# Behind an expert loop: two attention groups at a time, another order of the steps that follow, and constants built earlier

## What was changed

The buffers of the attention (`qs`, `G`, `prob`, `pts` and the small ones) get two sets, taken by odd and even groups, and group 2 uses the four PSUM banks `mo` that the loop has left. Behind the loop the steps of groups 1 and 2 alternate. Scale, mix, silu, residual and statistics of a group stand earlier and are interleaved with the attention and with the projection of earlier groups; the copies of q, k, v and gate are single steps. The transpositions of the normed tiles of all groups share one bank (`xb1`) and wait for the copy of the group before; the projections go to the other banks. The score maxima and exponentials of group 0 move from the loop to ahead of it. The constants `zero`, `identb`, `onerow` and `same_slot` and the zero fill of `rows` move on GpSimd from behind the gathers of the loop to ahead of them; the three selections on `rows` stay behind them.

The diff, cut to its core, with the indentation shortened:

```diff
-ATTEND_AT = ((-6, -6, -3, -1, 1, 3),)
...
-qs, G, prob, pts = r("qs", [P, 2, SEQ]), r("G", [P, 2, TPB, D]), r("prob", [P, 2, TPB, SEQ]), r("pts", [P, 2, TPB, SEQ])
-mz, cs, t1, nb, rs, ri = (r(n, [P, 2, TPB]) for n in ("mz", "cs", "t1", "nb", "rs", "ri"))
+set_of = lambda buf, g: buf[:, 2 * (g % 2):2 * (g % 2) + 2]
+qs2, G2, prob2, pts2 = r("qs", [P, 4, SEQ]), r("G", [P, 4, TPB, D]), r("prob", [P, 4, TPB, SEQ]), r("pts", [P, 4, TPB, SEQ])
+mz2, cs2, t12, nb2, rs2, ri2 = (r(n, [P, 4, TPB]) for n in ("mz", "cs", "t1", "nb", "rs", "ri"))
...
+xb1 = mo[:, 3, :]
+pj = lambda j: mo[:, j, :] if j < 3 else yb
...
+banks = lambda g: mo if g == 2 else at
+qp = lambda g, k: banks(g)[:, k, 0:SEQ]
+gp = lambda g, k, s: banks(g)[:, k, SEQ:SEQ + D + 1] if s == 0 else banks(g)[:, 2, k * (D + 1):(k + 1) * (D + 1)]
+sck = lambda g, k: banks(g)[:, k, :].rearrange("p (s t) -> p s t", s=TPB)
+pt = lambda g, k: banks(g)[:, k, :].rearrange("p (j s) -> p j s", j=TPB)
+op = lambda g, k: banks(g)[:, 2, k * TPB * D:(k + 1) * TPB * D].rearrange("p (s o) -> p s o", s=TPB)
...
-A_AT, B_AT, MAX_AT, EXP_AT, C_AT, D_AT = ({s: g for g, s in enumerate(steps)} for steps in zip(*ATTEND_AT))
+C_AT, D_AT = {-2: 0}, {0: 0}
...
-    def gather(j):
-      if j >= X_SLOTS:
-        pool.wait_ge(x_turned, j - X_SLOTS + 1)
-      nc.gpsimd.indirect_dma_start(xg[:, j % X_SLOTS, :], None, xd, bass.IndirectOffsetOnAxis(ap=source[:, j:j + 1], axis=0)).then_inc(x_got[j % X_SLOTS], 16)
-
-    pool.wait_ge(x_stored, 16 * GROUPS)
-    pool.wait_ge(planned, PLAN_SOURCE)
-    for j in range(ROUTED):
-      gather(j)
-    for n in range(X_SLOTS):
-      pool.wait_ge(x_got[n], 16 * len(range(n, ROUTED, X_SLOTS)))
-
     nc.gpsimd.memset(zero[:, :], 0.0)
     nc.gpsimd.tensor_copy(identb[:, :], ident[:, :])
     link(nc.gpsimd.memset(onerow[:, :], 0.0))
@@ -327,6 +318,19 @@
       link(nc.gpsimd.affine_select(out=same_slot[:, :, :], in_=same_slot[:, :, :], compare_op=ALU.not_equal, fill=1.0,
                     base=-n * SLOTS, pattern=[[0, XPT], [-1, SLOTS]], channel_multiplier=1))
     link(nc.gpsimd.memset(rows[:, :], 0.0))
+
+    def gather(j):
+      if j >= X_SLOTS:
+        pool.wait_ge(x_turned, j - X_SLOTS + 1)
+      nc.gpsimd.indirect_dma_start(xg[:, j % X_SLOTS, :], None, xd, bass.IndirectOffsetOnAxis(ap=source[:, j:j + 1], axis=0)).then_inc(x_got[j % X_SLOTS], 16)
+
+    pool.wait_ge(x_stored, 16 * GROUPS)
+    pool.wait_ge(planned, PLAN_SOURCE)
+    for j in range(ROUTED):
+      gather(j)
+    for n in range(X_SLOTS):
+      pool.wait_ge(x_got[n], 16 * len(range(n, ROUTED, X_SLOTS)))
...
-      pe.wait_ge(fold_out, 2) if g == 0 else pe.wait_ge(o_out, 2 * g)
+      if g == 0:
+        pe.wait_ge(fold_out, 2)
+      elif g == 1:
+        pe.wait_ge(o_out, 2)
+      elif g == 3:
+        pe.wait_ge(o_out, 4)
...
-      attend_a(A_AT[s]) if s in A_AT else None
-      attend_b(B_AT[s]) if s in B_AT else None
       attend_c(C_AT[s]) if s in C_AT else None
       attend_d(D_AT[s]) if s in D_AT else None
     def turn_x1(n):
       pe.wait_ge(normed1, n + 1)
+      if n > 0:
+        pe.wait_ge(xl_ready, n)
       for t in range(4 * n, 4 * n + 4):
-        last = nc.tensor.transpose(lg[:, n, (t % 4) * P:(t % 4 + 1) * P], xn[:, t, :], ident[:, :])
+        last = nc.tensor.transpose(xb1[:, (t % 4) * P:(t % 4 + 1) * P], xn[:, t, :], ident[:, :])
...
-    for g in (1, 2):
-      attend_a(g)
-      attend_b(g)
-      attend_c(g)
-      attend_d(g)
+        nc.tensor.matmul(pj(j), wh1[:, j, :], xh[:, sl], start=True, stop=False)
+        nc.tensor.matmul(pj(j), wh1[:, j, :], xl[:, sl], start=False, stop=False)
+        nc.tensor.matmul(pj(j), wl1[:, j, :], xh[:, sl], start=False, stop=True).then_inc(qkv_ready, 1)
+
+    attend_a(1)
+    attend_a(2)
+    attend_b(1)
+    attend_b(2)
+    attend_c(1)
+    attend_c(2)
+    attend_d(1)
+    attend_d(2)
     attend_a(3)
     attend_b(3)
     turn_x1(0)
     attend_c(3)
     attend_d(3)
     pe.wait_ge(y_out, ROUTED)
-    pe.wait_ge(o_out, 2 * GROUPS)
+    pe.wait_ge(o_out, 6)
     project(0)
     for n in range(1, GROUPS):
       turn_x1(n)
       project(n)
...
+    attend_exp(0)
     for s in STEPS:
       gate(s + 2) if valid(s + 2) else None
       take_y(s) if valid(s) else None
       take_x(s + 4) if valid(s + 4) else None
-      attend_out(A_AT[s]) if s in A_AT else None
-      if s in EXP_AT:
-        attend_exp(EXP_AT[s])
...
-    def attend_act(g, before_pt=()):
-      attend_out(g)
-      attend_exp(g)
-      for g1 in before_pt:
-        scale_first(g1)
-      attend_pt(g)
-
-    attend_act(1)
-    attend_act(2, (0,))
+      nc.scalar.activation(vT[:, n * BANK:(n + 1) * BANK], pj(2), ACT.Identity, bias=cols[:, COL["b1v"]:COL["b1v"] + 1]).then_inc(qv_out, 1)
+
+    attend_out(1)
+    attend_out(2)
+    attend_exp(1)
+    attend_exp(2)
+    attend_pt(1)
+    scale_first(0)
+    attend_pt(2)
     silu_of(0)
     attend_out(3)
+    scale_first(1)
+    attend_exp(3)
+    silu_of(1)
     take_xh(0)
-    attend_exp(3)
-    scale_first(1)
     attend_pt(3)
-    silu_of(1)
-    take_qv(0)
-    take_xh(1)
     scale_first(2)
     silu_of(2)
-    take_qv(1)
+    take_q(0)
+    take_xh(1)
+    take_v(0)
+    scale_first(3)
+    take_q(1)
     take_xh(2)
-    scale_first(3)
-    take_qv(2)
     silu_of(3)
+    take_v(1)
+    take_q(2)
     take_xh(3)
-    take_qv(3)
+    take_v(2)
+    take_q(3)
+    take_v(3)
...
+    attend_max(0)
     dve.wait_ge(planned, PLAN_EXPERTS)
     dve.wait_ge(gu_loaded, 32)
     for s in STEPS:
       copy_w(s + 4) if valid(s + 4) else None
       fuse(s + 2) if valid(s + 2) else None
-      attend_max(MAX_AT[s]) if s in MAX_AT else None
...
-    def add_and_norm(g):
-      residual(g)
-      stats1_of(g)
-      norm1_of(g)
+      nc.vector.tensor_scalar(gate[:, n * BANK:(n + 1) * BANK], pj(3), cols[:, COL["bgate"]:COL["bgate"] + 1], None, ALU.add).then_inc(kg_out, 1)
     attend_max(1)
+    attend_max(2)
+    mix(0)
     attend_sum(1)
-    attend_max(2)
+    residual(0)
+    stats1_of(0)
     attend_sum(2)
-    mix(0)
-    add_and_norm(0)
     attend_max(3)
+    norm1_of(0)
+    mix(1)
+    residual(1)
+    stats1_of(1)
     take_xl(0)
+    norm1_of(1)
+    mix(2)
+    residual(2)
     attend_sum(3)
-    mix(1)
-    take_kg(0)
-    add_and_norm(1)
+    stats1_of(2)
+    take_k(0)
     take_xl(1)
-    mix(2)
-    take_kg(1)
-    add_and_norm(2)
+    take_g(0)
+    norm1_of(2)
+    mix(3)
+    residual(3)
+    stats1_of(3)
+    take_k(1)
     take_xl(2)
-    mix(3)
-    take_kg(2)
-    add_and_norm(3)
+    take_g(1)
+    norm1_of(3)
+    take_k(2)
     take_xl(3)
-    take_kg(3)
+    take_g(2)
+    take_k(3)
+    take_g(3)
```

More of the change, by code:

```diff
@@ L307, in _ @@
                             nc.gpsimd.tensor_copy(bqb[:, n, :], cols[:, COL["bq0"] + n:COL["bq0"] + n + 1].to_broadcast([P, P])).then_inc(bvb_ready, 1)
+                        nc.gpsimd.memset(zero[:, :], 0.0)
+                        nc.gpsimd.tensor_copy(identb[:, :], ident[:, :])
+                        link(nc.gpsimd.memset(onerow[:, :], 0.0))
+                        link(nc.gpsimd.memset(onerow[96:99, :], 1.0))
+                        link(nc.gpsimd.memset(same_slot[:, :, :], 0.0))
+                        for n in range(XPT):
+                            link(nc.gpsimd.affine_select(out=same_slot[:, :, :], in_=same_slot[:, :, :], compare_op=ALU.not_equal, fill=1.0,
+                                                         base=-n * SLOTS, pattern=[[0, XPT], [-1, SLOTS]], channel_multiplier=1))
+                        link(nc.gpsimd.memset(rows[:, :], 0.0))
                         def gather(j):
@@ L319, in _ @@
                             pool.wait_ge(x_got[n], 16 * len(range(n, ROUTED, X_SLOTS)))
[L321 to L329, removed]
                         for n in range(3):
@@ L394, in attend_a @@
                         def attend_a(g):
-                            pe.wait_ge(fold_out, 2) if g == 0 else pe.wait_ge(o_out, 2 * g)
+                            if g == 0:
[4 more added lines that the diff above has]
+                                pe.wait_ge(o_out, 4)
                             for k in range(2):
                                 x = xb(2 * g + k)
-                                nc.tensor.matmul(qp(k), Am[:, :], x, start=True, stop=True)
+                                nc.tensor.matmul(qp(g, k), Am[:, :], x, start=True, stop=True)
                                 for s in range(TPB):
-                                    last = nc.tensor.matmul(gp(k, s), x[:, s * P:(s + 1) * P], VO[:, :], start=True, stop=True)
+                                    last = nc.tensor.matmul(gp(g, k, s), x[:, s * P:(s + 1) * P], VO[:, :], start=True, stop=True)
                                 last.then_inc(qg_ready, 1)
@@ L408, in attend_b @@
                                 for s in range(TPB):
-                                    last = nc.tensor.matmul(sck(k)[:, s, :], qs[:, k, s * P:(s + 1) * P], xb(b), start=True, stop=True)
```

(66 more changed lines are left out.)

## What the kernel has to compute

```python
xn = layernorm(x)
s = attention0(xn)              # softmax attention, one sequence at a time, 256 x 256 scores
g = silu(moe0(xn))              # 8 experts, the 2 best of each token, weighted
x = x + s * g
xn = layernorm(x)               # and from here layer 1:
s = attention1(xn)              # begins with q, k, v and gate = xn @ w + b
g = silu(soft_moe1(xn))
x = x + s * g
```

## The kernel as it stood

| | |
|---|---|
| time, median of 3 runs | 570.34 us (568.6 to 574.5) |
| time of the profiled execution | 570.43 us |
| its span in the profile | 568.7 us |
| busy: TensorE matmul, VectorE, GpSimd, ScalarE | 79%, 74%, 66%, 42% of the span |
| mean granted TensorE clock | 0.925 of full speed |
| stages on the trace: expert loop | about 42 to 119 us |
| behind the loop, layer 0 | about 119 to 212 us |
| layer 1 | from 212 us on |

### One profiled run, no edit

The page is one execution under the profiler, slowest core; times in us unless marked ns, Lnnn a source line. Parts: engine busy times, 40 slices in busy tenths (PEclk is TensorE's granted clock), DMA queues, the critical chain, the costliest instruction groups (busy, mean ns, idle before and its releaser), DMA issues.

```text
span 568.7 us, 8224 instructions
## 1 busy us (share of the span) xinstructions
PE 448.6 (79%) x2714; PEld 355.9 (63%) x2722; DVE 422.9 (74%) x664; ACT 240.3 (42%) x512; POOL 372.6 (66%) x239
## 2 busy tenths in 40 slices
PE   3947989866464447999999978997974999987592
PEld 3937988754353333555555526897963999977592
DVE  6473775722745537999999977896889788798964
ACT  2147565455432225666666653611660232331240
POOL 5027555737720016999999995960678999999207
PEclk9988999999865669999999999998987999998987
DMA  7722233111200029995000000000000000000312
GB/s 213 220 88 65 74 85 72 42 40 51 54 25 1 0 120 199 129 280 85 0 0 0 0 1 1 1 10 1 1 0 1 2 0 0 0 1 2 108 41 74
DMA packets 29190, 29.65 MB, mean 52 GB/s; under 512 B 3827, under 2 KB 24819, under 8 KB 28518
## 3 DMA queue, kind: packets, MB, share of 16 engines
q1 hardware_dynamic: 26886, 24.58, 17.8%
q0 software_dynamic: 2272, 4.66, 3.6%
HBM read 20.37 MB, written 8.86 MB: 51 GB/s over the span
## 4 chain that ended last, share of the span: by engine, by line
POOL 37%; DVE 10%; PE 6%; issue 5%; ACT 3%; POOLq 0%; DVEq 0%
POOL l_Z L1031 10%; POOL prod L1070 8%; POOL l_Z L1027 8%; POOL l_q L1077 5%; PE l_acc L1412 4%; DVE prod L1259 1%; DVE l_xs L1283 1%; DVE sc L1265 1%; POOL l_ew L1060 1%; POOL sc L1082 1%; DVE l_ew L1301 1%; DVE xn L1259 1%; PE l_acc L1465 1%; ACT sc L1193 1%; POOL l_ew L1062 1%
## 5 line engine op out<-in xcount | busy, mean ns | idle before, releaser
L1375 PE MATMUL l_acc<-l_Z,l_xs 128*128 128x512 f32 x128 | 63.2, 616 | 7.1 <-POOL l_Z L1031 7.0
L312 POOL DMA_INDIRECT l_xg<-l_x_d,l_source x39 | 37.8, 969 | 46.4 <-DVE l_source L727 23.5
L1027 POOL TENSOR_TENSOR l_Z<-l_Z,l_am 128x1024 f32<-128x1024 f32 x32 | 61.3, 1914 | 5.0 <-DVE g_ffn L1224 4.5
L1070 POOL TENSOR_TENSOR prod<-sc,l_v 128x2048 f32<-128x2048 f32 (+15 forms) x16 | 60.0, 3751 | 5.1 <-ACT sc L1196 3.2
L1031 POOL TENSOR_TENSOR l_Z<-l_Z,l_sr 128x1024 f32<-128x1024 f32 x32 | 61.4, 1920 | 1.5 <-DVE l_sr L1230 1.5
L455 PE MATMUL l_lg<-l_xT,l_wj 128*128 128x128 f32 x312 | 44.3, 287 | 6.4 <-DVE l_fu L757 4.5
L1443 PE MATMUL l_lg<-xhl,ph 128*128 128x256 f32 (+1 forms) x128 | 48.7, 381 | 0.0
L455 PEld LDWEIGHTS l_lg<-l_xT,l_wj 128*128 128x128 f32 x312 | 39.3, 198 | 10.5 <-DVE l_wj L763 8.2
L1123 ACT ACTIVATE l_Z<-l_Z 128x1024 f32<-128x1024 f32 x32 | 33.9, 1061 | 25.4 <-POOL l_Z L1027 25.4
L1363 PE MATMUL l_lg<-ph,l_xth 128*128 128x512 f32 x64 | 43.2, 675 | 1.8 <-DVE g_ffn L1224 1.7
L1116 ACT ACTIVATE l_Z<-l_lg 128x1024 f32<-128x1024 f32 x32 | 32.7, 1023 | 23.1 <-PE l_lg L1366 23.1
(11 more groups left out here) (286 smaller groups left out, 1219.2 us busy)
## 6 DMA issues: line engine op xcount, KB each, us to landing
l_y_d<-l_yo SPq DMA_DIRECT2D x39, 64.0 KB, 1.5
a_qkv_d<-sc SPq DMA_DIRECT2D x2, 1024.0 KB, 4.5
x_res<-in_x SPq DMA_DIRECT2D x4, 256.0 KB, 3.4
sc<-in_gating SPq DMA_DIRECT2D x1, 1024.0 KB, 8.3
sc<-in_up SPq DMA_DIRECT2D x1, 1024.0 KB, 10.9
l_x_d<-xn SPq DMA_DIRECT2D x4, 256.0 KB, 6.1
prod<-in_phiT SPq DMA_DIRECT2D x1, 1024.0 KB, 4.9
a_qkv_d<-prod SPq DMA_DIRECT2D x1, 1024.0 KB, 7.5
```

The costliest lines, as they stand in the source:

```text
L1027: nc.gpsimd.tensor_tensor(zhalf(v), zhalf(v), over_slots(am, v), ALU.subtract).then_inc(zs, 1)
L1070: nc.gpsimd.tensor_tensor(prod[:, k, :, off:], sc[:, t:t + 1, off:].broadcast_to([P, HD, SEQ - off]), vv[:, :, 0:SEQ - off], ALU.mult).the ...
L1375: last = nc.tensor.matmul(acc_p[:, n, :], xs[:, k, :], Z[:, k, n * BANK:(n + 1) * BANK], start=False, stop=True, skip_group_check=True)
```

## On the chip

Faster: a run takes 4.7% less time than it did.

The changed kernel takes 543.62 us (543.33 to 543.88, four runs) against 569.47 us for the kernel before (568.43 to 574.5); the ratio over the runs is 0.9529, 95% interval 0.9471 to 0.9587 (that of the two medians is 0.955). The profiled execution took 543.71 us, its span is 541.6 us instead of 568.7.

| us | before | after | difference |
|---|---|---|---|
| loop's end | 119.36 | 114.86 | -4.5 |
| from there to layer 1 | 92.97 | 69.25 | -23.7 |
| layer 1 to the end | 356.4 | 357.5 | +1.1 |
| span | 568.7 | 541.6 | -27.1 |

What follows compares the result with a forecast made beforehand. Bound behind the loop: a dependency chain across three engines, with 40 us of gather issuing as floor. 570.3 - 18 (behind the loop) - 2.2 - 1.6 (loop) = 548.5, put at 550 us; 8 in 10 between 543 and 560.

Steps and rivals of the forecast that it cites:

- waits not foreseen: Whole kernel: allowance that raised the summed forecast from 548.5 to 550 us.
- That the stage is a chain across engines, wholly on the path: Behind the loop: groups 1, 2 and 3 pass three engines in single file, layer 1 starting only at the end.
- About 31 us instead of 49 after the last gathers, VectorE filled to 85%: After the last gathers' issue: VectorE filled to 85% rather than 54%, some work done earlier; 18 us off.
- The gathers stay and set the floor: Behind the loop: 40 us of gather issuing on GpSimd stay, and the last group's data land only behind them.
- The loop: In the loop: 2.2 us off from moving exponentials and table loads ahead, 1.6 from moving the zero fill of `rows`.
- The strongest way to the other side: Behind the loop: new fixed orders wait for each other, 2.4 us for three groups, about 577 us; chance of slower 0.03.

## Afterwards

### Why the prediction was right in kind and short in size

The prediction said 550 us: 18 us off behind the expert loop and 3.8 in it, less 1.5 for waits not foreseen. The kernel takes 543.6 us, 26 off in the medians and 27 in the traces: 23.7 us behind the loop, 4.5 in it, and 1.1 given back in layer 1, which is within that layer's scatter (354.6 to 357.7 us).

**What the main cause is.** The order of the steps on VectorE and ScalarE. Before, a group's residual, statistics and norm stood behind the copies of the projection of the group before, so that the groups went through the chain one by one, the transpositions of groups 1, 2 and 3 15.0 and 13.8 us apart with 6 to 7 us of TensorE waiting for VectorE's norm ahead of each. With the old order alone put back into the changed kernel, the stage between the loop and layer 1 grew from 69.3 to 83.9 us and the single file returned (14.6 and 13.2 us apart, 6 to 7 us of waiting); the kernel took 558.07 us. That is 14.7 of the 23.7 us. With the attention of the two groups made serial again the stage took 73.2 us, 3.9 more; with the old PSUM banks for transpositions and projections 71.1 us, 1.9 more. These three add up to 20.4. The other 3.3 us were lost in none of the three, so they are gained by something that all of them kept, or by either of two parts alone; no run splits them.

Some of this gain, about 2 us, is TensorE's clock. The projection of the last group, with which the stage ends, ran at a granted clock of 0.56 before, close to the lower of the two levels (1.2 of 2.4 GHz), and at 1.00 after; its twelve matmuls took 5.2 us and 3.1. Between the projection ahead of it and this one TensorE had stood idle for 7.5 us before and for 1.4 us after. With the old order alone put back they took 4.8 us at 0.60. The stretch of that projection, before and after (PE, PEld, DVE, ACT, POOL, granted clock, DMA share, GB/s):

```profile
206.00:211.30 5.30, 5.17 (x12) 3.78 (x12) 0.82 (x2) 1.37 (x2) 0.00 (x0) 0.56 0.42 172
179.50:182.60 3.10, 3.06 (x12) 2.17 (x12) 1.35 (x3) 1.38 (x2) 0.00 (x0) 1.00 0.20 85
```

**That the stage is a chain across engines, wholly on the path: right.** The gain of the stage reached the end of the kernel, less about 1 us.

**"About 31 us instead of 49 after the last gathers, VectorE filled to 85%": the step that was mis-sized.** Measured from the last gather's end it is 26.0 us instead of 50.5, a gain of 24.5 instead of 18. The picture behind it was wrong as well: VectorE is busy 15.5 of those 26.0 us, 60%, hardly more than the 55% before (27.7 of 50.5); with the old order alone put back it is 55% again (22.6 of 41.0). What shrank was the work left there. Of its 44 us in the whole stage VectorE now does 27.8 beside the gathers and did 16.3 before. The prediction had said that groups 0, 1 and most of 2 would be normed beside the gathers, and groups 0 and 1 were; but its estimate raised the filling and let nearly all the work stay behind them (85% of 31 us is 26.4). It should have asked for each step whether it can run before the last gathered data come.

**"The gathers stay and set the floor": wrong for the end of the stage.** The prediction took the landing of the last group's rows, behind 40 us of issuing on GpSimd, as what the end waits for. With half of them left out, the last one was issued 20.7 us earlier, and the stage got only 3.4 us shorter, 65.9 us. The trace says where they do count: VectorE waits 6.8 us for the first mix, whose scaling ScalarE starts when the gathered rows land, and group 1's scaling stands on ScalarE ahead of the exponentials of group 3 and of its own silu, so it holds up that residual. Nor is it VectorE's own work alone: with 3.5 us of it left out the first matmul of projection 1, which waits for VectorE's split, came 2.0 us earlier, but the stage got only 0.75 us shorter, no more than two traces of the same stage differ. From group 2 on it is the steps that hand over from engine to engine, as these lines of the changed kernel's timeline show (the mix of group 0, the first matmul of projection 1, the copy and the silu behind it, the residual of group 3):

```profile
130.13 1.14 DVE L834 SCALAR_TENSOR_TENSOR g_ffn<-xn,w,g_ffn 128x128 f32<-128x128 f32 x4 [6.83 <-ACT g_ffn L612]
...
162.03 0.79 PE L501 MATMUL l_lg<-xhl,wh 128*128 128x512 f32 x1 [5.57 <-DVE xhl L872]
...
167.52 0.60 ACT L621 ACTIVATE xhl<-l_lg 128x512 fp32r<-128x512 f32 x1 [3.12 <-PE l_lg L491]
168.02 0.62 ACT L617 ACTIVATE g_ffn<-g_ffn 128x512 f32<-128x512 f32 x1
...
168.67 0.69 DVE L839 TENSOR_TENSOR g_ffn<-g_ffn,s_att 128x512 f32<-128x512 f32 x1 [3.97 <-ACT g_ffn L617]
```

The last group's mix was done at 164.7 us. Its silu on ScalarE stood behind a high-part copy of group 2, that behind a transposition, and that behind the whole of projection 1, so VectorE waited 4.0 us. And TensorE, which no longer waits for the norm ahead of these transpositions, waits behind them: 5.6 and 5.4 us for VectorE's split of groups 1 and 2 ahead of their projections. Whether moving the silu or the splits ahead would gain any of this was not tried.

**The loop: right, 4.5 us instead of 3.8.** Read at the weight copy of tile 31, before any constant is built, the loop is 2.5 us ahead (95.93 against 98.42 us; predicted 2.2, a figure given without its working): the exponentials of the first group and the table loads on either side of them, 4.5 us of ScalarE in one piece (46.70 to 51.22), no longer stop a step. The copy before and after:

```profile
98.42 0.43 DVE L763 COPY l_wj<-sc 128x512 f32 x1 [0.97 <-PE l_lg L455]
```

```profile
95.93 0.43 DVE L775 COPY l_wj<-sc 128x512 f32 x1 [0.71 <-PE l_lg L464]
```

The other 2.0 us (predicted 1.6) come from the zero fill: GpSimd's fill and selections stretched four weight copies of VectorE to 2.00 and 2.25 us before, and three to 1.39, 2.09 and 2.25 after. With both parts of the loop put back, exponentials and constants, the loop's last product came at 117.42 us instead of 112.40, 5.0 later, with 2.04 us for the copy beside the fill again. As the loop's end also scatters by 1.7 us where nothing of it differs (114.5 to 116.2 us), and the copy of tile 31 by 1.8 (95.6 to 97.4), neither the 4.5 us nor its split is firm to better than about 2 us.

The Trainium skill, "SBUF — State Buffer", section "Who interferes with whom", says that a VectorE copy can take the port pair that it shares with GpSimd and then one of the two waits for the other's whole instruction, while a two-input operation with only one input in SBUF takes no part in that. The trace agrees: the copies go from 0.43 to 2.25 us, and the product between them, with one input in PSUM, keeps its 0.40.

**The strongest way to the other side, new waits between the orders, did not come about.** The prediction's rival, 577 us, had the single bank tie each transposition to the split of the group before and add 2.4 us for each of three groups to the single file. The wait for the group before is in the program, but the transpositions of groups 1, 2 and 3 stand 11.3 and 10.6 us apart, less than the 15.0 before.

### What to carry to other kernels

When a stage is a chain of steps repeated for several groups, look first at which engine's fixed order puts the late steps of one group ahead of the early steps of the next: putting the early ones first was most of the gain here, with the same instructions. To size it, sort the busiest engine's work into what can run before the last data arrive and what cannot, rather than guess how full the engine will get. And before a transfer is called the floor, see whose wait it ends in the last group: here the last gathers could have come 20 us earlier for 3.4 us.

### What the runs showed of the hardware

The time between ScalarE's Exp and Silu is one table load of 1.28 us, and nothing more could be seen around it: before the change the load at 46.70 us ends at 47.98 and the next exponential starts at 48.00. The Trainium skill, "ScalarE: Activation LUTs", section "What ACT_TABLE_LOAD costs", gives 1283 ns for the load, which the trace bears out, and adds a drain of about 1380 ns for each switch, which this trace does not show.

Unexpected was how far unchanged parts move from one trace to another: the same loop ended between 114.5 and 116.2 us, and the same layer 1 took 354.6 to 357.7 us, with the granted clock of one 28 us stretch at 0.94 in one trace and 1.00 in another. Differences under about 2 us in one profile say little of a change; even a single weight copy deep in that loop stood anywhere between 95.6 and 97.4 us.
